# Second scan stage with one two-bank projection buffer, all odd input terms on GpSimd, block input on VectorE

### What is the reference?

```python
hidden = rmsnorm(residual, norm_w)
u, z = split(hidden @ in_w)
u = silu(conv4(u) + cb)
dt_r, Bm, Cm = split(u @ xp_w)
dt = softplus(dt_r @ dt_w + dt_b)
for t in tokens:                               # h: 128 channels x 16 states
    h = exp(dt[t] * A) * h + (dt[t] * u[t]) * Bm[t]
    y[t] = (h * Cm[t]).sum(states)
y = (y + u * D) * silu(z)
residual = residual + y @ out_w
```

### Which lines change?

All eight odd states get their input term from GpSimd, in both stages, so eight instead of nine rows are spread by TensorE for each item; the rings are adapted. Stage m1 gets its own code on ScalarE, TensorE and VectorE: banks 6 and 7 become one buffer `pp` of 1024 tokens, which the uses of an item hold one after another (scale, z, x, the output of the item before, dt, B and C, then the chain of the step size), with whole-width instructions. `block_in` moves from GpSimd (slot 5) to VectorE (end of slot 15), and the reciprocal root it reads now lies in `pp`. The z projection takes its second half from the shifted lower rows of the input. The residual of the item before moves from slots 7 and 8 to slot 5. The decays of the even states use two buffers instead of three.

```diff
-BY_POOL = (1, 3, 5, 7, 9, 11, 13)
+BY_POOL = (1, 3, 5, 7, 9, 11, 13, 15)
 BY_DVE = tuple(s for s in range(NS) if s not in BY_POOL)
 NP, ND = len(BY_POOL), len(BY_DVE)
 RING_OF = ((0, 1, 2, 0, 1, 2, 0, 1), (2, 0, 1, 2, 0, 1, 2, 1))
-DBU_OF = tuple(tuple((j + par) % 3 for j in range(NP)) for par in range(2))
+DBU_OF = RING_OF
 
...
         pbank = psum[:, 7, :]
+        pp = psum[:, 6:8, :]
...
+        m1 = Phase("m1", N_M1, 5, 1)
+
+        UPDATED_OF = {"m2": 4 * B, "m1": B}
 
...
             def shift(ph, m):
 
                 sp.wait_ge(ph.xp, m.n + 1)
-                sp.dma_start(xp[m.par][C:P, 5:4 + L], xp[m.par][0:C, 4:3 + L]).then_inc((ph.shift0, ph.shift1)[m.par], 16)
+                sp.dma_start(xp[m.par][C:P, 5:5 + L], xp[m.par][0:C, 4:4 + L]).then_inc((ph.shift0, ph.shift1)[m.par], 16)
...
                 def body(q, first, left):
-                    if first:
+                    if first and ph.kind == "m2":
                         block_in(q)
                         block_in(q + 1)
+                    if first:
                         input_term(q, 0)
                     for k in range(NS // 2):
                         if k + 1 < NP:
@@ -620,7 +639,7 @@
                         elif k == 7 and left > 0:
                             input_term(q + 1, 0)
                         product(q, k)
-                        if k == in_step and left > 1:
+                        if k == in_step and left > 1 and ph.kind == "m2":
                             block_in(q + 2)
 
...
+                def decay_ps(q, s):
...
+                    nc.scalar.activation(bbc_flat[1], dt[q.par][:], ACT.Exp,
+                                         scale=wpost[q.par][:, V_A + s:V_A + s + 1]).then_inc(ph.da_ps, 1)
+
+                def square_in(m):
+
+                    act.wait_ge(ph.post_ev, m.n + 1)
+                    if not (m.k is None and m.c == 0):
+                        act.wait_ge(ph.pre_mm, scale_count(m + -1))
+                    nc.scalar.activation(square, R[:, bass.ds(m.image * L, L)], ACT.Square).then_inc(ph.sq, 1)
+
+                def scale_out(m):
+
+                    act.wait_ge(ph.pre_mm, scale_count(m))
+                    nc.scalar.activation(rstd, pp_flat[0:C, :], ACT.Ln, bias=eps_c[0:C, :]).then_inc(ph.pre_ev, 1)
+                    act.wait_ge(ph.pre_ev, scale_count(m))
+                    nc.scalar.activation(pp_flat[0:C, :], rstd, ACT.Exp, scale=-0.5).then_inc(ph.rstd, 1)
+
+                def z_out(m):
+
+                    act.wait_ge(ph.pre_mm, use_count(m, Z))
+                    wait(act, ph.dtu, m.n)
+                    nc.scalar.activation(raw[:, 1, :], pp_flat, ACT.Copy).then_inc(ph.pre_ev, 1)
+
+                def x_out(m):
+
+                    act.wait_ge(ph.pre_mm, use_count(m, X))
+                    nc.scalar.activation(raw[:, 0, :], pp_flat, ACT.Identity,
+                                         bias=wpre[m.par][:, ph.col["conv_b"]:ph.col["conv_b"] + 1]).then_inc(ph.pre_ev, 1)
+
+                def silus(m):
+
+                    act.preload_act_table_set(SILU)
+                    act.wait_ge(ph.pre_ev, use_count(m, X))
+                    wait(act, ph.du, m.n - 1)
+                    nc.scalar.activation(us[m.par][:, 0, :], raw[:, 0, :], ACT.Silu).then_inc(ph.us, 1)
+                    wait(act, ph.yz, m.n - 1)
+                    nc.scalar.activation(us[m.par][:, 1, :], raw[:, 1, :], ACT.Silu).then_inc(ph.us, 1)
+                    act.preload_act_table_set(LN_EXP)
...
+                def dt_out(m):
+
+                    bias = wpre[m.par][:, ph.col["dt_b"]:ph.col["dt_b"] + 1]
+                    act.wait_ge(ph.pre_mm, use_count(m, DT))
+                    act.wait_ge(ph.us, 2 * m.n + 2)
+                    nc.scalar.activation(absx, pp_flat, ACT.Abs, bias=bias)
+                    nc.scalar.activation(relu, pp_flat, ACT.Relu, bias=bias).then_inc(ph.pre_ev, 1)
...
+                def bc_out(m):
+
+                    act.wait_ge(ph.pre_mm, use_count(m, BC))
+                    wait(act, ph.bbc, ND * (m.n - 1))
+                    wait(act, ph.saved[m.par], 16 * m.half)
+                    nc.scalar.activation(bcx[m.par], pp_flat[C:P, :], ACT.Copy).then_inc(ph.pre_ev, 1)
...
+                def log_part(m):
+
+                    act.wait_ge(ph.ex, m.n + 1)
+                    act.wait_ge(ph.pre_ev, use_count(m, BC))
+                    nc.scalar.activation(pp_flat, expx, ACT.Square, bias=half_b).then_inc(ph.sqk, 1)
+                    nc.scalar.activation(logs, expx, ACT.Ln, bias=one_c).then_inc(ph.ln, 1)
+
+                def dt_copy(m):
+
+                    act.wait_ge(ph.dtu, m.n + 1)
+                    nc.scalar.activation(dt[m.par][:], pp_flat, ACT.Copy).then_inc(ph.dt, 1)
...
+                def body(q, first, left):
+                    if first:
+                        square_in(q)
+                        scale_out(q)
+                        square_in(q + 1)
+                        for s in range(NS):
+                            front(q, s)
+                        scale_out(q + 1)
+                        square_in(q + 2)
+                        decay_sb(q, 0)
+                    for s in range(NS):
+                        if s + 1 in BY_POOL:
+                            decay_ps(q, s + 1)
+                        if s + 2 in BY_DVE:
+                            decay_sb(q, s + 2)
+                        if left > 0:
+                            front(q + 1, s)
+                        if s == 14 and left > 1:
+                            scale_out(q + 2)
+                            square_in(q + 3)
+                    if left > 0:
+                        decay_sb(q + 1, 0)
+
+                over_scans(act, ph.items, body)
...
                     for s in range(NS):
                         if s % 2 == 1 and s + 1 < NS:
                             spread_b(q, s + 1)
-                        if s == NS - 2:
-                            spread_b(q, NS - 1)
...
+                def skip_term(q):
...
+                    pe.wait_ge(ph.us, 2 * q.n + 1)
+                    wait(pe, ph.yz, q.n)
+                    for h in range(2):
+                        i = nc.tensor.matmul(ypsum[:, h, :], wpost[q.par][:, V_D:V_D + DI], us[q.par][:, 0, HALVES[h]],
+                                             start=True, stop=False)
...
+                def scale(m):
+
+                    pe.wait_ge(ph.sq, m.n + 1)
+                    if not (m.k is None and m.c == 0):
+                        pe.wait_ge(ph.pre_ev, scale_count(m) - 1)
+                    wait(pe, ph.dt, m.n)
+                    for h in range(2):
+                        i = nc.tensor.matmul(pp[:, h, :], mean_c[0:C, :], square[:, HALVES[h]], start=True, stop=True)
+                    i.then_inc(ph.pre_mm, 1)
...
+                def project_z(m):
...
+                    pe.wait_ge(ph.xp, m.n + 1)
+                    pe.wait_ge((ph.wpre0, ph.wpre1)[m.par], 16 * (m.half + 1))
+                    pe.wait_ge((ph.shift0, ph.shift1)[m.par], 16 * (m.half + 1))
+                    pe.wait_ge(ph.pre_ev, use_count(m, Z) - 1)
+                    for h in range(2):
+                        rows_h = HALF[h]
+                        i = nc.tensor.matmul(pp[:, h, :], w[rows_h, W_Z:W_Z + DI], x[rows_h, 4 + h + h * HL:4 + h + (h + 1) * HL],
+                                             start=True, stop=True)
+                    i.then_inc(ph.pre_mm, 1)
...
+                def project_x(m):
...
+                    pe.wait_ge(ph.pre_ev, use_count(m, X) - 1)
+                    for h in range(2):
+                        for k in range(PAIRS):
+                            i = nc.tensor.matmul(pp[:, h, :], w[:, W_CONV + k * DI:W_CONV + (k + 1) * DI],
+                                                 x[:, 4 + h * HL - 2 * k:4 + (h + 1) * HL - 2 * k], start=(k == 0), stop=(k == PAIRS - 1))
+                    i.then_inc(ph.pre_mm, 1)
...
+                def project_dt(m):
+
+                    o = ph.col["dt"]
+                    pe.wait_ge(ph.us, 2 * m.n + 1)
+                    pe.wait_ge(ph.pre_ev, use_count(m, DT) - 1)
+                    if not (m.k is None and m.c == 0):
+                        pe.wait_ge(ph.post_ev, up + m.n - 1)
+                    for h in range(2):
+                        i = nc.tensor.matmul(pp[:, h, :], wpre[m.par][:, o:o + DI], us[m.par][:, 0, HALVES[h]], start=True, stop=True)
+                    i.then_inc(ph.pre_mm, 1)
...
+                def project_bc(m):
+
+                    pe.wait_ge(ph.pre_ev, use_count(m, BC) - 1)
+                    for h in range(2):
+                        i = nc.tensor.matmul(pp[:, h, :], wpre[m.par][:, W_BC:W_BC + DI], us[m.par][:, 0, HALVES[h]], start=True, stop=True)
+                    i.then_inc(ph.pre_mm, 1)
+
+                def project_out(m, free, chains):
+
+                    pe.wait_ge(ph.yz, m.n + 1)
+                    pe.wait_ge(ph.pre_ev, free)
```

(210 more changed lines are left out.)

57 lines of the change are left out of this document (49 added, 8 removed).

### What does the profiler show before the change?

One profiled execution on the slowest core, in us unless ns is written; L12 is line 12 of the kernel. 1 busy time (PEld: TensorE's weight loads), 2 busy tenths in 40 slices (PEclk: granted clock), 3 DMA queues, 4 the chain that ended last, 5 costly groups with the idle time before them and its releaser, 6 DMA issues. The chain is left out here.

```text
span 4682.8 us, 40849 instructions
## 1 busy us (share of the span) xinstructions
PE 4121.8 (88%) x10016; PEld 1443.2 (31%) x10016; DVE 3772.8 (81%) x2998; ACT 2457.8 (52%) x2772; POOL 3502.6 (75%) x1079
## 2 busy tenths in 40 slices
PE   3899898998699999999999999999999999997888
PEld 1333333332233333333333333333333333332222
DVE  4888888886288888888888888888888888893555
ACT  2444444442455556555555555655555555544665
POOL 2888788885288888888988888888888888980000
PEclk8999999997599999999999999999999999997999
DMA  5555555554255655555555555555555555552222
GB/s 157 202 196 202 204 201 196 194 196 138 75 204 208 217 209 207 209 214 213 207 212 210 207 209 209 204 208 214 209 210 208 208 207 216 209 197 84 91 94 89
DMA packets 184767, 882.86 MB, mean 189 GB/s; under 512 B 24112, under 2 KB 32688, under 8 KB 118672
## 3 DMA queue, kind: packets, MB, share of 16 engines
q1 hardware_dynamic: 184720, 882.31, 52.4%
HBM read 845.87 MB, written 17.50 MB: 184 GB/s over the span
## 5 line engine op out<-in xcount | busy, mean ns | idle before, releaser
L595 POOL TENSOR_TENSOR prod<-hst,c_sb 128x2048 f32<-128x2048 f32 x512 | 2314.7, 4521 | 372.3 <-PE psum L987 238.0
L987 PE MATMUL psum<-prod,ident 128*128 128x512 f32 x4096 | 1985.0, 627 | 3.4 <-POOL prod L595 3.4
L1298 DVE TENSOR_TENSOR_SCAN hst<-dA,psum 128x1024 f32<-128x1024 f32 x576 | 1316.2, 2285 | 72.4 <-DVE psum L1277 49.0
L987 PEld LDWEIGHTS psum<-prod,ident 128*128 128x128 f32 x4096 | 784.3, 199 | 1183.4 <-issue 1103.5
L587 POOL TENSOR_TENSOR dbu<-dtu,dbu 128x1024 f32<-128x1024 f32 x448 | 1056.7, 2359 | 119.3 <-DVE dtu L1329 114.5
L1298 DVE TENSOR_TENSOR_SCAN hst<-psum,dbu 128x1024 f32<-128x1024 f32 x448 | 1019.2, 2275 | 13.6 <-POOL dbu L587 13.3
L1277 DVE TENSOR_TENSOR psum<-dtu,psum 128x1024 f32<-128x1024 f32 x576 | 701.6, 1218 | 230.9 <-PE psum L969 230.9
L1005 PE MATMUL psum<-xin,wpre 128*128 128x512 f32 (+1 forms) x960 | 521.0, 653 | 55.9 <-DMA wpre<-w_m 23.6
L699 ACT ACTIVATE psum<-dt,wpost 128x1024 f32<-128x1024 f32 x336 | 375.3, 1117 | 314.9 <-DVE hst L1298 314.0
L685 ACT ACTIVATE dA<-dt,wpost 128x1024 f32<-128x1024 f32 x432 | 491.2, 1137 | 8.5 <-ACT dt L788 8.4
L969 PE MATMUL psum<-rows,ident 32*128 32x512 f32 x1152 | 345.8, 678 | 149.2 <-DVE hst L1298 149.1
(11 more groups left out here) (159 smaller groups left out, 3341.3 us busy)
## 6 DMA issues: line engine op xcount, KB each, us to landing
c_sb<-bc_scratch SPq DMA_DIRECT2D x512, 1024.0 KB, 4.6
dbu<-bc_scratch SPq DMA_DIRECT2D x448, 512.0 KB, 5.4
gsp<-g_scratch SPq DMA_DIRECT2D x64, 512.0 KB, 3.7
xin<-xin SPq DMA_DIRECT2D x64, 255.8 KB, 5.2
wpre<-w_m SPq DMA_DIRECT2D x48, 322.0 KB, 4.9
wpre<-w_m SPq DMA_DIRECT2D x16, 386.0 KB, 5.0
wpost<-v_m SPq DMA_DIRECT2D x48, 104.0 KB, 4.4
bc_scratch<-rows SPq DMA_DIRECT2D x32, 128.0 KB, 2.5
```

What stands on the lines that cost most here:

```text
L595: nc.gpsimd.tensor_tensor(prod[RING_OF[q.par][k]][:], hst[RING_OF[q.par][k]][:], c_sb[k % 2][:], ALU.mult).then_inc(ph.prod, 1)
L987: i = nc.tensor.matmul(ypsum[:, h, :], ident[:], prod[RING_OF[q.par][k]][:, j, h * HL:(h + 1) * HL], start=False, stop=(k == NS // 2 - 1 a ...
L1298: nc.vector.tensor_tensor_scan(hst[RING_OF[q.par][s // 2]][:, s % 2, :], decay, term, 0.0, ALU.mult, ALU.add).then_inc(ph.scan, 1)
```

### How fast was the old version?

| what | value |
|---|---|
| median of 3 runs (lowest, highest) | 4689.39 us (4684.14, 4692.68) |
| the profiled execution, its own time | 4684.63 us |
| span in the trace | 4682.8 us |
| busy, PE / DVE / POOL / ACT | 4121.8 / 3772.8 / 3502.6 / 2457.8 us |
| share of the span, PE / DVE / POOL / ACT | 88% / 81% / 75% / 52% |
| mean granted TensorE clock | 0.938 of full speed |

### What did the forecast say?

No engine alone was taken to limit m1: three were each about 90% busy, with losses in handoffs. Gains of 67 us in m1 and 16 in m2 took 4689 to 4606 us, between 4505 and 4715 in 8 of 10 cases.

### Faster or slower?

Change in run time: +2.4%.

The changed kernel takes 4806.56 us (median of 4 runs, 4783.99 to 4812.38) against 4687.24 us before; the ratio is 1.0244, 95% interval 1.0209 to 1.0279. It is slower by 119 us. The profiled execution took 4809.69 us, with a span of 4807.9 us and a mean granted clock of 0.925.

What follows compares the result with a forecast made beforehand.

Steps and rivals of the forecast that it cites:

- The limit: Stage m1: no engine alone limits; PE, DVE and POOL each about 90% busy, the loss in handoffs, item 61.5 us.
- The terms: m1, each item: POOL gains one input term of 2.36 us, DVE loses one of 1.22 us, PE loses one spread.
- The missing spread: One spread less on PE: about 1.2 us an item in m1; in m2 1 us for 16 items, 16 us.
- The gain that was counted: m1: two of three balanced engines 1 us lighter, some waits vanish; 1.4 us for each of 48 items, 67 us.
- the step that failed: m1: block input leaves POOL (2.35 us) with its wait of 1.3 us an item; DVE gains it at 1.22 us.
- The other side: m1's one wide buffer, used serially: 48 items lose about 1 us net, time 4725 us; chance of slower 0.20.
- the waits at the residual: m1, slot 5: residual waits for PE's skip and output products, costing DVE about 2 us, PE 1.5 us an item.

### Why was the prediction wrong?

The kernel was forecast at 4606 us, faster by 83, and took 4806.6 us, slower by 119. The loss lies in m1, the second scan stage, which has 48 items (an item is one sequence in one layer): from its first to its last scan it took 2943.9 us before and 3102.6 us after.

**The limit.** That PE, VectorE and GpSimd are nearly balanced in m1, each about 90% busy, with 6 us of handoffs in an item of 61.5 us, was right, and so was that no engine gets more work: all three are less busy after the change.

**The terms.** GpSimd makes eight instead of seven input terms of an item, and TensorE spreads one row less. The missing spread was priced at 16 us in m2, the first scan stage; it gave 30 us there. In m1 it was counted as making TensorE 1.2 us an item lighter, but with the eight terms alone, in the old m1 code, m1 took 2967.9 us. That is 24 us more than before, and the executions of one kernel spread over up to 28 us, so no gain in m1 shows. The whole kernel then took 4669.4 us against 4687.

**The gain that was counted.** The largest term of the forecast, 1.4 us gained in each of m1's 48 items, doesn't follow from the prices beside it: VectorE's lost input term and its new block input cancel at 1.22 us each, and TensorE alone gets lighter. TensorE's work did fall by 0.8 us an item (55.9 to 55.1) and VectorE's by 0.5 (54.7 to 54.2), but the item didn't get shorter by it: even with the main cause below removed, m1 takes as long as before, and VectorE's waits then add up to 7.3 us an item, against 6.8 before.

**The block input, the step that failed.** The change moves the block input, which multiplies the residual by the reciprocal root of its mean square, from GpSimd to VectorE. The prediction counted it there at 1.2 us an item and let its wait for that root, 1.3 us an item on GpSimd, go. The length was right (1213 ns). The wait didn't go: it grew to 127.2 us in 33.9 items, 3.75 us an item, and it now stood on the engine that every scan needs. The root comes from the scale, TensorE's product that takes the mean of the squares. In the old code the scale had a bank that was free while the step size was still worked on in the other. An item of the kernel before, from the gating (L1305, VectorE's product of y and silu(z)) over the two halves of the scale (L1043) to ScalarE's copy of dt (L788), with which the step size leaves its bank:

```profile
2209.31 1.22 DVE L1305 TENSOR_TENSOR y<-us,psum 128x1024 f32<-128x1024 f32 x1 [1.72 <-PE psum L987]
...
2231.97 1.12 PE L1043 MATMUL psum<-tmp,mean_c 64*128 64x512 f32 x2
...
2237.71 1.12 PE L1043 MATMUL psum<-tmp,mean_c 64*128 64x512 f32 x2
...
2249.53 0.60 ACT L788 ACTIVATE dt<-psum 128x512 f32<-128x512 f32 x1 [6.75 <-DVE dtu L1329]
```

The halves of the scale start 22.7 and 28.4 us after the gating, and the copy ends at 40.8 us. In the new code both use the one two-bank buffer, so the scale has to come after the step size, and the change put it later still: mean positions in eleven items are 32.0 us after the gating for the end of ScalarE's copy of dt, which frees the buffer, and 40.2 us for the start of the scale, behind a spread and the sums of product 4 on TensorE. An item of the changed kernel, with the copy (L969), that spread (L1274) and the scale (L1304):

```profile
2194.77 1.02 ACT L969 ACTIVATE dt<-psum 128x1024 f32<-128x1024 f32 x1
...
2196.99 2.08 PE L1274 MATMUL psum<-rows,ident 32*128 32x512 f32 x4 [4.26 <-DVE hst L1690]
...
2204.91 1.98 PE L1304 MATMUL psum<-tmp,mean_c 64*128 64x512 f32 x4
```

TensorE stood idle for 4.26 us until a scan let that spread begin, and the scale, whose buffer came free at 2195.8 us, stood behind it. The root then came 3.7 us after VectorE was ready for it.

**The main cause.** That late scale accounts for nearly the whole loss. With the scale issued as soon as the buffer is free, and nothing else moved, the wait at the block input is 0.0 us, the kernel takes 4633.2 us, and m1 takes 2945.4 us against 3102.6 with the late scale and 2943.9 before the change. The opposite fits the same loop: with the block input 3.4 us later, and its shift copy behind a C load, the item took 68.3 instead of 64.9 us; what each of these two edits added was not separated. It is a loop because each engine runs its list in order. Behind the block input stand VectorE's input term and scan 0; behind the bank that scan 0 frees stand TensorE's spread of state 2, the z projection and the sums; and the next scale comes at the end of those. This loop is read from the order of the code and the trace; of its links only the scale and the block input were moved. The Trainium skill's page "TensorE: Matmul & The Clock Gate", section "Architectural detail: the array is 16× 32×32, not 1× 128×128", states that the queues of ScalarE and VectorE are strictly first in, first out. The trace agrees: the input term's spread was done at 2207.95 us, and the term ran at 2210.54, behind a block input that had waited 4.50 us.

**The other side.** The prediction named the one serial buffer as its strongest risk and sized the waits at the residual well: about 2 us for VectorE and 1.5 us for TensorE, measured 1.97 and 1.47. Its time for that case, 4725 us, comes to 4721 us by its own terms (4689 + 48 - 16). It let these waits stand for the whole buffer and didn't ask which of its other uses would come late. Removing VectorE's wait at the residual by reordering gave 18 us of 4806 with the late scale and made m1 60 us longer with the early one, where a spread came later and VectorE waited for it (3.13 us an item); with the early scale alone 1.97 us an item still stand and m1 is as fast as before the change. What that wait costs by itself was not isolated.

**What one buffer costs.** The Trainium skill's page "Perfetto Trace Analysis", section "Matmuls", says that independent groups of matmuls should rotate through different PSUM banks, so that emptying one overlaps the next group. The late scale fits that rule (3.3 us an item lost without rotation), but with the scale in its earliest place the kernel with one buffer runs m1 in 2945 us, as the one with two banks did. That pair differs in the input terms too. With the same eight terms the old m1 code and its two banks took 2967.9 us, no less, so here the place in the order decides nearly all of the loss.

### What carries over to other kernels?

When a dependent operation moves to another engine, move its wait with it in the sum: follow its operand back to where it is produced, and ask when that producer can start in the new order. When two uses that had buffers of their own are joined in one, list every use with the time at which the buffer is free and the time at which its instruction is reached; a gap between the two (here 8 us at the scale) is a loss that the busy times don't show. A wait that vanishes while the period stays was an effect; delay or advance one link and see whether the period follows.

### What did the runs show of the hardware?

The granted TensorE clock in m1 was 0.94 after the change, against 0.97 before. Three windows of the changed kernel near the border of two items (length, then busy us and instructions of PE, PEld, DVE, ACT and POOL, granted clock, DMA share, GB/s):

```profile
2188.00:2195.00 7.00, 4.73 (x12) 1.71 (x12) 6.96 (x6) 2.41 (x3) 6.88 (x3) 1.00 0.69 273
2195.00:2199.00 4.00, 2.01 (x4) 0.51 (x5) 4.00 (x2) 0.80 (x1) 4.00 (x2) 0.73 0.42 138
2199.00:2205.00 6.00, 6.00 (x11) 2.42 (x9) 5.81 (x4) 1.12 (x1) 6.00 (x3) 0.61 0.55 221
```

PE was idle from 2192.7 to 2197.0 us. In the 6 us from 2199 on, although PE was busy throughout, the granted clock was 0.61 on average, mostly the lower level of 1.2 GHz, and eight records of the sums took 5.98 us where at full clock eight take 3.70 (another of the same group in that item). So the scale behind these sums came some 2.3 us later still in this item. The Trainium skill's page "Advanced Engine Details and Errata", section "Clock Domains", states that the array's clock is gated to 1.2 GHz when idle; the 0.61 behind the idle stretch agrees with it. It is not the main cause: with the early scale the mean clock in m1 is also 0.94, and m1 is 157 us shorter. For much of m1 the items of the changed kernel took 67.59, 64.64, 62.88 and 64.30 us in turn, where before nearly all took 61.4 to 61.5; no run here shows why they differ.
